# A four-layer block: the last batch's tail in two parts, 56 idle products, a new merge table, and the table products on VectorE

**Profile.** How to read it: one execution, slowest core, us unless ns; L and a number is a source line. 1 busy time by engine, 2 the same in 40 slices (tenths; PEclk the granted TensorE clock), 3 DMA queues, 4 the chain that set the end, 5 groups by cost and what they waited for, 6 DMA issues and landing times.

```text
span 583.8 us, 8713 instructions
## 1 busy us (share of the span) xinstructions
PE 464.1 (80%) x2757; PEld 350.5 (60%) x2763; DVE 436.5 (75%) x1746; ACT 266.1 (46%) x546; POOL 146.2 (25%) x214
## 2 busy tenths in 40 slices
PE   5456523688999999999999999999999998534560
PEld 4121113477865898886678973889698886313330
DVE  4387997684646778976876898887998899995326
ACT  4415671476355556544466455445655445210120
POOL 4422570545110023020014300221223403141100
PEclk9997765598999999999999999999999999857685
DMA  7806700001200001000000200000000000000000
GB/s 179 156 1 194 223 1 1 0 2 25 31 3 1 1 2 39 16 3 2 1 1 2 55 3 2 18 2 1 2 1 2 20 1 1 1 0 20 1 0 18
DMA packets 16159, 15.02 MB, mean 26 GB/s; under 512 B 1194, under 2 KB 14258, under 8 KB 16114
## 3 DMA queue, kind: packets, MB, share of 16 engines
q1 hardware_dynamic: 16114, 14.47, 10.5%
HBM read 9.15 MB, written 1.05 MB: 17 GB/s over the span
## 4 chain that ended last, share of the span: by engine, by line
PE 66%; DVE 24%; issue 4%; ACT 3%; POOL 1%; DMA 1%; POOLq 0%; SPq 0%; DVEq 0%
PE moe_h L851 19%; PE moe_y L863 19%; PE side L806 4%; PE side L904 3%; PE side L914 3%; PE side L922 2%; PE side L930 2%; PE side L892 2%; DVE area L1311 2%; DVE xn_head L1211 2%; PE side L713 2%; PE side L775 2%; DVE TOP L1301 1%; PE side L878 1%; DVE area L1502 1%
## 5 line engine op out<-in xcount | busy, mean ns | idle before, releaser
L1056 ACT ACTIVATE HT<-moe_h,W 128x256 f32<-128x256 f32 x256 | 116.1, 473 | 109.2 <-PE moe_h L851 108.8
L851 PE MATMUL moe_h<-xnT_moe,W 128*128 128x256 f32 x512 | 139.9, 390 | 1.3 <-ACT xnT_moe L997 0.8
L863 PEld LDWEIGHTS moe_y<-W,HT 128*128 128x128 f32 x1024 | 132.6, 193 | 10.0 <-issue 3.5
L863 PE MATMUL moe_y<-W,HT 128*128 128x128 f32 x1024 | 135.9, 277 | 0.0
L851 PEld LDWEIGHTS moe_h<-xnT_moe,W 128*128 128x128 f32 x512 | 88.5, 194 | 20.0 <-issue 10.1
L806 PE MATMUL side<-PT,VP 128*72 128x512 f32 x80 | 45.1, 652 | 5.7 <-ACT PT L1036 5.6
L1287 DVE SCALAR_TENSOR_TENSOR X<-moe_y,RW,X 128x128 f32<-128x128 f32 x128 | 38.7, 344 | 11.3 <-PE moe_y L863 10.6
L1311 DVE MATCH_REPLACE8 area<-TOP,area 128x77 f32<-128x77 f32 x192 | 40.6, 224 | 0.0
L1605 POOL TENSOR_TENSOR area<-area 128x128 f32<-128x128 f32 x16 | 7.4, 463 | 97.8 <-ACT area L1079 97.8
L1036 ACT ACTIVATE PT<-side 128x512 f32<-128x512 f32 x40 | 23.4, 593 | 17.7 <-PE side L791 9.6
L1301 DVE MAX8 TOP<-area 128x8 f32<-128x77 f32 x192 | 31.3, 226 | 0.0
(11 more groups left out here) (318 smaller groups left out, 866.9 us busy)
## 6 DMA issues: line engine op xcount, KB each, us to landing
W<-in_w SPq DMA_DIRECT2D x8, 512.0 KB, 8.2
QA<-Q SPq DMA_DIRECT2D x24, 128.0 KB, 3.8
X<-in_x SPq DMA_DIRECT2D x4, 256.0 KB, 6.6
out_dram<-FO SPq DMA_DIRECT2D x4, 256.0 KB, 2.3
KM<-area SPq DMA_DIRECT2D x6, 160.0 KB, 5.4
V<-in_vpack SPq DMA_DIRECT2D x1, 579.0 KB, 7.6
area<-in_r2pack SPq DMA_DIRECT2D x1, 576.0 KB, 6.3
area<-in_gpack SPq DMA_DIRECT2D x1, 576.0 KB, 8.4
```

Source lines behind the costliest of these rows:

```text
L851: pe.matmul(moe_h[n % 2][:, 0:HS], W1[:, e, c * P:(c + 1) * P], xnT_moe[:, b % 2, h * HS:(h + 1) * HS], start=True, stop=True).then_inc(mo ...
L863: mm = pe.matmul(moe_y[m % 2][:, t * P:(t + 1) * P], HT[:, m % 2, c, t * P:(t + 1) * P], W2[:, e, c, :], start=(c == 0), stop=(c == HC - 1))
L1056: act.activation(HT[:, m % 2, c, :], moe_h[n % 2][:, 0:HS], ACT.Relu, bias=wc("b1")[:, e * HC + c:e * HC + c + 1]).then_inc(moe_h_ready, 1)
```

**Starting point.**

| | before |
|---|---|
| median time | 586.14 us |
| profiled execution, time / span | 585.57 / 583.8 us |
| busy PE / DVE / ACT / POOL | 464.1 / 436.5 / 266.1 / 146.2 us |
| 60 to 75 us: DVE busy, PE clock | 14.58 of 15 us, 0.77 |
| 75 to 90 us: DVE busy, PE clock | 14.65 of 15 us, 0.56 |
| 105 to 120 us: PE busy, PE clock | 11.41 of 15 us, 0.69 |
| 200 to 300 us: PE busy, PE clock | 99.69 of 100 us, 1.00 |
| 400 to 500 us: PE busy, PE clock | 97.10 of 100 us, 1.00 |
| 515 to 530 us: PE busy, PE clock | 6.94 of 15 us, 0.50 |
| 545 to 560 us: PE busy, PE clock | 7.49 of 15 us, 0.66 |

**Computes.**

```python
x = x + attention(layernorm(x), ctx)                       # layer 0
scores = xn @ Wr + br; weights = softmax over the top 2     # experts
x = x + sum_i (relu(xn @ W1[i] + b1[i]) @ W2[i] + b2[i]) * weights[..., i]
# text layer, on t = layernorm(x)
c_t = mean over heads of softmax(top 32 scores) @ V
u = layernorm(t) * g + b, scaled and shifted by c_t @ W_film_in
dC = C * (exp(dt A) - 1) / A
K = 2 * real(sum_n dC * exp(dt A * l))                      # l = 0 .. L-1
y = irfft(rfft(u, 2L) * rfft(K, 2L)) + u * D_skip
y = y scaled and shifted by c_t @ W_film_out
h = t + y
h = h + gelu(layernorm(h) @ W1 + b1) @ W2 + b2
x = x + layernorm(h)
# last layer, on q = layernorm(x)
x = x + (round(q / s_q) @ round(rhs / s_r)) * s_q * s_r
```

**Patch.**

- The last batch's tail from `idft` on is done twice, on row tiles 0 and 2 and on tiles 1 and 3 (stream Z holds the second part). Only in the last batch do waits count parts.
- 28 steps of 2 products each (`warm`, stream W) are added, 14 steps in batch 0 and 14 in the last batch; their results are not used.
- `ORDER` is a new table for all streams.
- The five products of each of the four table blocks are issued to VectorE in place of GpSimd; two waits of `kgen_ang` and `kgen_rot` on GpSimd go with them.

```diff
+LAST = B - 1
+def half_steps(b, h):
+    ffn, out, quant = (k + (str(h) if b == LAST else "") for k in ("ffn", "out", "quant"))
+    return [("idft", b, h), ("s4_out", b, h), ("ln_stats", b, ffn),
+            ("ln_apply", b, ffn), ("norm_T", b, ffn), ("ffn_up", b, h), ("ffn_down", b, h),
+            ("ln_stats", b, out), ("ln_apply", b, out), ("ln_stats", b, quant), ("ln_apply", b, quant),
+            ("quant", b, h), ("quant_T", b, h), ("quant_mm", b, h)]
+def tail_steps(b):
+    return [("dft", b, 0), ("spectrum", b, 0)] + half_steps(b, 0)
+def part(b, i):
+    h = half_of(b, i)
+    if h is not None:
+        return slice(h, T, 2)
...
 ORDER = """
-S H2 S H4 K F H6 F4 H K3 H15 K H K2 H6 K9 H2 K H3 E6 K2 E3 H3 E3 K E H E2 H K2 E K H C E5 K E2 H E H C E6 H C H2 E2
...
-O T2 O T4 O T5 O20
+S H2 S H5 K H2 K W2 F2 W2 F W2 F W6 F H3 K H K2 H2 W K H2 K H18 K8 H W K H2 K H2 K3 H E10 H E6 H2 K E2 K H C2 K E6 K
...
+E5 C O E T E C T O C U3 T4 U O T2 W U T7 O T O U T6 W O W T3 W O6 W7 O3 Z O Z W Z2 O2 Z O Z O3 Z2 O W2 Z2 O Z2 O Z O
+Z
 """
...
+    if kind == "warm":
+        return [("setup_k", 0, 0)] if b == 0 else [("moe_up", B - 1, (HN - 1, E8 - 1, HC - 1))]
+WARM, WARM_MM = 14, 2
+def warm_steps():
+    return [("warm", b, n) for b in (0, B - 1) for n in range(WARM)]
...
+        "Z": half_steps(LAST, 1),
+        "W": warm_steps(),
...
+                if kind == "warm":
+                    if b == 0:
+                        pe.wait_ge(w_in, 16)
+                    else:
+                        pe.wait_ge(moe_h_ready, HC * HN * E8 * B)
+                    for n in range(WARM_MM):
+                        pe.matmul(moe_h[n % 2][:, 0:HS], W[:, 0:P], W[:, 0:HS], start=True, stop=True)
...
                 if kind == "idft":
                     dst, full = free_for(pe, kind, b, i)
                     pe.wait_ge(y_a, 14 * (b + 1))
-                    for half in range(2):
+                    for half in range(2)[part(b, i)]:
...
-                    if i >= 2:
-                        dve.wait_ge(g_pool, GP["t4", i - 2])
                     gelem(("y0", i), dve.tensor_tensor(G1a[:], u32, av, ALU.mult))
...
-                    if i >= 2:
-                        dve.wait_ge(g_pool, GP["tab", i - 2])
...
+                if kind == "kgen_mul":
+                    G1b, G1c, G2b = G1b2[i % 2], G1c2[i % 2], G2b2[i % 2]
+                    p1 = ga["p1"][:, DH * i:DH * (i + 1)].unsqueeze(2).broadcast_to((P, DH, CA))
+                    p2 = ga["p2"][:, DH * i:DH * (i + 1)].unsqueeze(2).broadcast_to((P, DH, CA))
+                    dve.wait_ge(g_act, GA["s2", i])
+                    gelem(("t1", i), dve.tensor_tensor(G1b[:], G1b[:], p1, ALU.mult))
+                    gelem(("t2", i), dve.tensor_tensor(G1c[:], G1c[:], p2, ALU.mult))
+                    gelem(("t3", i), dve.tensor_tensor(G1b[:], G1b[:], G1c[:], ALU.add))
+                    dve.wait_ge(g_act, GA["e2", i])
+                    gelem(("t4", i), dve.tensor_tensor(G1d[:], G1d[:], G1b[:], ALU.mult))
+                    gelem(("tab", i), dve.tensor_tensor(G2c[:], G2c[:], G2b[:], ALU.mult))
```

More of the change, by code:

```diff
@@ L169 @@
[L169 to L173, removed]
@@ new lines, in tail_steps, with half_of, norm_of, turn @@
+def tail_steps(b):
+    return [("dft", b, 0), ("spectrum", b, 0)] + half_steps(b, 0)
+def half_of(b, i):
+    if b < LAST or i in TEXT or i in ("attn", "moe"):
+        return None
+    return int(i[-1]) if isinstance(i, str) else i
+def norm_of(i):
+    return i if i in TEXT else i.rstrip("01")
+def turn(b, i):
+    return b + 1 + (half_of(b, i) or 0)
+def part(b, i):
+    h = half_of(b, i)
+    if h is not None:
+        return slice(h, T, 2)
+    return slice(0, T) if i not in TEXT else slice(TEXT.index(i) * HT_, (TEXT.index(i) + 1) * HT_)
@@ L191, in unit_at, with tiles_of @@
     return m // (HN * E8), (m // E8 % HN, m % E8)
-def tiles_of(kind):
-    return range(TEXT.index(kind) * HT_, (TEXT.index(kind) + 1) * HT_) if kind in TEXT else range(T)
+def tiles_of(b, i):
+    return range(T)[part(b, i)]
 def needed(step, former):
     kind, b, i = step
+    if kind == "warm":
+        return [("setup_k", 0, 0)] if b == 0 else [("moe_up", B - 1, (HN - 1, E8 - 1, HC - 1))]
+    if kind == "moe_up" and i == (0, 0, 0) and b == 0:
+        return [("norm_T", b, "moe"), ("warm", 0, WARM - 1)]
+    if kind in HALVED and half_of(b, i) == 1:
+        first = (kind, b, 0 if i == 1 else i[:-1] + "0")
+        return [first] + ([former] if former is not None else [("spectrum", b, 0)])
     if kind == "smax":
@@ L269, in needed @@
     return [former] if former is not None else []
+HALVED = {s[0] for s in half_steps(LAST, 1)}
+WARM, WARM_MM = 14, 2
+def warm_steps():
+    return [("warm", b, n) for b in (0, B - 1) for n in range(WARM)]
 def streams():
@@ L700, in _ @@
                 if kind == "quant_mm":
-                    sp.wait_ge(out_ready, b + 1)
-                    sp.dma_start(out[b].rearrange("(t p) d -> p t d", p=P), FO[:]).then_inc(out_stored, 16)
-            sp.wait_ge(out_stored, 16 * B)
+                    sp.wait_ge(out_ready, turn(b, i))
+                    r = part(b, i)
+                    sp.dma_start(out[b].rearrange("(t p) d -> p t d", p=P)[:, r], FO[:, r]).then_inc(out_stored, 16)
+            sp.wait_ge(out_stored, 16 * (B + 1))
         @block.tensor
@@ L711, in transpose4 @@
                 ready()
-                for t in tiles_of(i):
-                    mm = pe.transpose(dst[0:width, t * P:(t + 1) * P], src(t), ident)
+                name = i if kind == "norm_T" else "attn"
+                for n, t in enumerate(tiles_of(b, name)):
+                    o = n if half_of(b, name) is not None else t
+                    mm = pe.transpose(dst[0:width, o * P:(o + 1) * P], src(t), ident)
                 mm.then_inc(full, 1)
@@ L920, in _ @@
                         if c == 0:
-                            emptied(pe, "norm_T", b, "ffn")
-                        pe.matmul(dst[:], vc("w1f")[:, c * P:(c + 1) * P], xnT["ffn"][:], start=True, stop=True)\
-                          .then_inc(full, 1)
+                            emptied(pe, "norm_T", b, "ffn" if b < LAST else "ffn" + str(i))
+                        if b < LAST:
+                            pe.matmul(dst[:], vc("w1f")[:, c * P:(c + 1) * P], xnT["ffn"][:], start=True, stop=True)\
+                              .then_inc(full, 1)
+                        else:
+                            pe.matmul(dst[:, 0:HS], vc("w1f")[:, c * P:(c + 1) * P], xnT["ffn"][:, i * HS:(i + 1) * HS],
+                                      start=True, stop=True).then_inc(full, 1)
                 if kind == "ffn_down":
@@ L926, in _ @@
                     for c in range(HC):
-                        emptied(pe, "ffn_up", b, 0, c)
-                    for t in range(T):
+                        emptied(pe, "ffn_up", b, i, c)
+                    for t in range(len(tiles_of(b, i))):
+                        o = t + (i * HT_ if b == LAST else 0)
                         for c in range(HC):
-                            mm = pe.matmul(dst[:, t * P:(t + 1) * P], GL[:, c, t * P:(t + 1) * P],
+                            mm = pe.matmul(dst[:, t * P:(t + 1) * P], GL[:, c, o * P:(o + 1) * P],
                                            vc("w2f")[:, c * D:(c + 1) * D], start=(c == 0), stop=(c == HC - 1))
@@ L934, in _ @@
                     dst, full = free_for(pe, kind, b, i)
-                    pe.wait_ge(q_int, b + 1)
-                    for t in range(T):
-                        mm = pe.transpose(dst[:, 0:S // 2].bitcast(BF16)[:, t * P:(t + 1) * P], qb[:, t, :], identb[:])
+                    pe.wait_ge(q_int, turn(b, i))
+                    for n, t in enumerate(tiles_of(b, i)):
+                        mm = pe.transpose(dst[:, 0:S // 2].bitcast(BF16)[:, n * P:(n + 1) * P], qb[:, t, :], identb[:])
                     mm.then_inc(full, 1)
@@ L940, in _ @@
                     dst, full = free_for(pe, kind, b, i)
-                    emptied(pe, "quant_T", b, 0)
+                    emptied(pe, "quant_T", b, i)
                     if b == 0:
                         emptied(pe, "setup_rhs", 0, 0, 0)
-                    for t in range(T):
-                        mm = pe.matmul(dst[:, t * P:(t + 1) * P], qbT[:, t * P:(t + 1) * P], rqT[:], start=True, stop=True)
+                    for t in range(len(tiles_of(b, i))):
+                        o = t + (i * HT_ if b == LAST else 0)
+                        mm = pe.matmul(dst[:, t * P:(t + 1) * P], qbT[:, o * P:(o + 1) * P], rqT[:], start=True, stop=True)
                     mm.then_inc(full, 1)
                 if kind == "kgen_mm":
-                    pe.wait_ge(g_pool, GP["tab", i])
+                    pe.wait_ge(g_dve, GD["tab", i])
                     dst, full = free_for(pe, kind, b, i)
@@ L997, in _ @@
                         act.activation(xnT_moe[:, b % 2, :], src[:], ACT.Copy).then_inc(read, 1)
```

(104 more changed lines are left out.)

70 lines of the change are left out of this document (25 added, 45 removed).

**Effect.** Faster: a run takes 5.5% less time than it did.

The changed kernel takes 553.74 us (median of 4, 553.59 to 556.01) against 586.08 us: a ratio of 0.9453, with a 95% interval of 0.9435 to 0.9472, or 32.3 us less. The forecast was 14 us less.

The account below looks back on a forecast made before the run. Limits in turn: VectorE until about 109 us, TensorE in the middle, then the last batch's tail as one chain after 526.5 us. 586.1 - 4 + 2 - 10 - 2 = about 572 us, range 564 to 580.

Parts of the forecast that it names:

- the start: Up to the expert products at about 109 us, paced by VectorE: net 3 to 5 us earlier, entered as 4 us less.
- the last batch's tail: After 526.5 us, one chain of waiting engines: 10 us less from two parts, about 2 us less from idle products.
- the middle: 150 to 500 us, TensorE 97 to 100% busy: nothing to give back, the new table may lose 1 to 3 us.
- the 7.6 us: Before the expert products: one block's seven VectorE angle operations take 11.73 us beside GpSimd's products, 4.14 us with GpSimd quiet.
- The strongest way to slower: Moved products and row maxima behind idle products delay first experts 12 us, middle loses over tail's gain: 592 us; slower 0.04.
- two parts: From the inverse transform to the end: 30 to 32 us in two parts instead of 41.4 us, 10 us less.
- the clock: Inverse transform, 6.03 us against 3.65 us at full clock: idle products during the spectrum recover about 2 us.
- the 28 early idle products: Before the expert products, mostly among the film products, ahead of the rest of the row maxima: given nothing.

**Why the prediction was wrong.**

The direction was right and the time, 572 us with 564 to 580, was not: the kernel took 553.7 us, 32.3 us less where 14 were forecast. The forecast added up 4 us from the start, 12 from the last batch's tail and a loss of 2 in the middle. Measured in the profiled executions were 6.5 us less up to the first expert product, 14.1 less from the first to the last, 3.8 more up to the last batch's forward transform, 2.1 less up to its inverse transform and 12.9 less behind it.

**The main cause is the new merge table together with the products moved to VectorE.** With the old table back, in front of the last inverse transform, and all the rest changed, the kernel took 586.3 us, as before the change. The table alone gave 9 to 10 us (576.0 us); the products moved alone cost 7 us (593.8 us, ratio 1.012); moved in the new table they are worth 11 us (564.6 us with them back on GpSimd, 553.7 with them on VectorE). The sign of the move hangs on the table. Table and move together are some 21 of the 32 us. The tail's parts and the idle products give the other 11: with both added to the new table, and the products still on GpSimd, 576.0 us became 564.6.

**The step that failed: the middle.** The forecast read TensorE as 97 to 100% busy from 150 to 500 us, said that it had nothing to give back, and charged 1 to 3 us for a new order. From the first to the last expert product the time fell from 379.5 to 365.4 us. Of this 3.8 us came back in the stage behind it, where VectorE has 2.1 us more work and the idle products cost 0.8 us, so the middle gave about 10 us net where a loss of 2 was forecast. It has two halves.

- From the 81st of TensorE's 1024 instructions of the experts' second layer on (a float32 product is two instructions), the new table takes 330.9 us whatever else is changed, and the old one 338.3 us. This half is the table's alone. 3.1 us of the 7.4 are idle time of TensorE that is gone; the other 4.3 us lay inside a stretch that counted as busy (335.25 us of 338.32). The starts of the instructions show them. A second-layer instruction is drawn 276 ns long while the next one usually starts after 112 ns, so a pause of up to 164 ns counts as busy. Summed over this stretch, the pauses by which a start came more than 30 ns later than is usual for its shape were 13.3 us in 93 places before and 6.7 us in 71 after. Starts sooner than usual give another 1.5 us. At their usual distances the instructions come to 326.7 us before and 327.5 after, so the gain is not work moved out of the stretch. In the Trainium skill, the page "Perfetto Trace Analysis", section "Identifying the Most-Contended Engine", says that matmul busy share is not a good measure of how close one is to the limit, because matmuls are pipelined, and to look at weight loads too. This trace agrees: 99.1% busy before, yet 2.2% shorter after, with weight loads at 268.3 us both times, 79% of the stretch before and 81% after.
- The first 41 us of the experts were not looked at by themselves, although the profile had them at a clock of 0.69 and TensorE with 11.4 of 15 us busy from 105 to 120 us. There the moved products pay 6.6 us. With them on GpSimd in the new table, the last angle block and rotation on VectorE ran from 98.3 to 114.1 us and the routing weights were formed at 116.3 us; with them on VectorE, the block and rotation run from 99.0 to 107.1 us and the weights are formed at 110.9 us. TensorE's 3.12 us wait and two stretches of half clock go with it. The new table alone, with the products on GpSimd, made this part 2.1 us longer than before.

**The start: a size nearly right, for a wrong reason.** Forecast were 4 us, from VectorE freed of GpSimd ahead of the first expert product; measured 6.5. The premise was sound: the seven operations of the third angle block took 11.7 us beside GpSimd and 4.1 us without. But in the new table this block takes 4.1 us with the products on GpSimd as well, since they no longer fall beside it: the 7.6 us that the forecast gave to the move are not lost in this table even without it. With the new table alone the first expert product came at 102.6 us already, with the products back on GpSimd in the changed kernel at 103.3 and in the changed kernel at 102.8. The table made the start; ahead of the first expert the move changed 0.5 us. In these three kernels the first angle block began at 51.7 to 52.2 us, against 55.7 before, so that some 3.5 us of the 6.5 lie ahead of the angle blocks altogether.

**The strongest way to slower named the right suspect at the wrong cost.** The 16 us of products on VectorE were to hold back the first experts by 12 us. With the products moved alone, in the old table, the first expert product came 2.4 us earlier, but the part up to the 81st second-layer instruction took 12.6 us more: TensorE waited at its table products, in order, for VectorE, 4.48 and 6.26 us, with half clock from within each wait. In the new table the products stand early enough (the fourth set ends 1.2 us before TensorE takes it).

**The tail: right behind the inverse transform, short ahead of it.** Forecast were 10 us from two parts and 2 us from the clock, 12 in all, and from the inverse transform's start to the last operation 41.4 us became 29.0. With the tail whole in the changed kernel, that stage took 42.7 us to the end of the span instead of 31.3, so the parts gave 11.4 us there, and 10 by the medians. The idle products gave 4 us where 2 were forecast: the inverse transform got back 2.3 us, as priced, and the forward transform ahead of it, which the forecast left out, 2.1 us (5.77 to 3.67). Without the idle products the forward and inverse transforms took 5.66 and 5.96 us instead of 3.67 and 3.69 and the kernel 557.6 us, 4 us more. At the start the 28 early idle products gave and cost nothing (first expert product at 102.7 us without them, 102.8 with them), as forecast.

**VectorE beside GpSimd.** The traces show a 128x512 product of two tiles going from 0.69 us to between 1.43 and 2.71 us and a 128x512 operation with constants from 0.43 or 0.49 to between 1.16 and 2.02 us while GpSimd works. In the Trainium skill, "SBUF — State Buffer", section "Who interferes with whom", states a rule for this: a VectorE instruction with two inputs in SBUF, or in a two-port mode, contends for shared ports with a GpSimd instruction that reads SBUF, and in a two-port mode whichever is issued first holds them for its whole instruction. The durations here fit that; what each instruction waited for inside its own duration is not in the trace.

What stays open: which of the table's exchanges took the short pauses out of TensorE's busy time; 4 of the 11 us that the medians put on the moved products, which the profiled execution does not show; and why the kernel with the whole tail had its first expert product at 99.7 us, with the same list and the same work ahead of it.

**What to carry to other kernels.**

- In a kernel whose engines walk one merged list, moving work to another engine and finding the new list is one change: the same move cost 7 us in one list and was worth 11 in the other. Time them together, and when a part is tested alone, ask which in-order queue now waits at its old place.
- A stretch with TensorE 99% busy at full clock still held 2% for a new order. Measure each order between the same two landmarks, add up the distances between the starts of products as well as the idle time, and look at the first tens of microseconds of a long busy stretch by themselves.
- A serial tail of small operations on one batch, with engines that hand over to each other, gave back about a quarter here when cut in two parts (42.7 us to 31.3). Idle products paid 4 us around the transforms of this tail and nothing at the start, where VectorE set the pace.

**What the runs showed of the hardware.**

An expected thing with an unexpected size: a wait of TensorE cost more than itself. With the products moved alone, TensorE waited 6.26 us at one table product, up to 149.5 us, and had half clock from 146.8 to 157.0 us, in which the 64 small instructions of that product took 3.60 us instead of 2.20 and the next eight of the experts' second layer 1.91 us instead of 1.05.

And the order of one list repeats to a tenth of a microsecond: five kernels with the new table, and different work around it, take 330.9 us for the last 944 second-layer instructions and what lies between them, three with the old table 338.3 us.
